# Splitting VectorE functions at their waits for their own results, with a new call order on all engines

**Profile.** One profiled execution on the slowest core, in us unless ns is written; L12 is line 12 of the kernel. 1 busy time (PEld: TensorE's weight loads), 2 busy tenths in 40 slices (PEclk: granted clock), 3 DMA queues, 4 the chain that ended last, 5 costly groups with the idle time before them and its releaser, 6 DMA issues.

```text
span 111.0 us, 2076 instructions; the slowest of 8 cores (109.6 to 111.0 us)
## 1 busy us (share of the span) xinstructions
PE 98.9 (89%) x702; PEld 91.2 (82%) x702; DVE 86.9 (78%) x249; ACT 73.6 (66%) x155; POOL 60.7 (55%) x56
## 2 busy tenths in 40 slices
PE   4998999999999999999999999999999998979000
PEld 4897988997999997999999999999979995756000
DVE  3299267986987967779996896899568799899990
ACT  4332639999997499995769978487996267532000
POOL 4073309579889999980048694003848610551550
PEclk9999999999999999999999999999999999999985
DMA  2989999991000000000000000000001000002005
GB/s 43 276 247 321 303 341 358 344 322 68 0 0 6 3 0 0 0 0 6 0 0 0 6 0 0 0 0 0 9 22 75 0 3 0 0 0 100 0 0 189
DMA packets 3195, 8.44 MB, mean 76 GB/s; under 512 B 360, under 2 KB 624, under 8 KB 2928
## 3 DMA queue, kind: packets, MB, share of 16 engines
q1 hardware_dynamic: 3168, 8.29, 23.1%
q10 hardware_dynamic: 16, 0.01, 0.1%
HBM read 7.25 MB, written 1.05 MB: 75 GB/s over the span
## 4 chain that ended last, share of the span: by engine, by line
PE 62%; DVE 16%; ACT 10%; issue 4%; DMA 2%; POOL 2%; DVEq 0%; POOLq 0%
PE ps L1165 6%; PE ps L1159 6%; PE ps L1160 6%; PE ps L1121 6%; PE ps L1133 5%; PE ps L1132 5%; PE ps L1140 5%; PE ps L1236 3%; PE ps L1022 3%; DVE xr L875 2%; PE ps L1201 2%; DVE z_all L865 2%; DMA a_sb<-in_a_rows 2%; DVE st L830 2%; ACT Wo_hi L394 2%
## 5 line engine op out<-in xcount | busy, mean ns | idle before, releaser
L311 POOL TENSOR_TENSOR h_lo<-h_full,h_hi 128x512 fp32r<-128x512 f32 x16 | 21.1, 1331 | 12.8 <-ACT h_hi L394 12.8
L1159 PE MATMUL ps<-Wo_hi,h_hi 128*128 128x256 f32 x64 | 16.5, 288 | 0.0
L1160 PE MATMUL ps<-Wo_lo,h_hi 128*128 128x256 f32 x64 | 16.1, 281 | 0.0
L788 DVE SCALAR_TENSOR_TENSOR h_full<-h_full,ps 128x512 f32<-128x512 f32 x16 | 10.9, 685 | 4.8 <-ACT h_full L475 4.6
L320 POOL TENSOR_TENSOR place_x<-place_x,rows_sb 128x512 f32<-128x512 f32 (+1 forms) x5 | 5.4, 1078 | 13.5 <-issue 7.4
L1159 PEld LDWEIGHTS ps<-Wo_hi,h_hi 128*128 128x128 f32 x64 | 12.0, 188 | 0.1
L1132 PE MATMUL ps<-Y_hi,W_hi 128*128 128x256 f32 x48 | 12.2, 284 | 0.0
L1160 PEld LDWEIGHTS ps<-Wo_lo,h_hi 128*128 128x128 f32 x64 | 12.1, 188 | 0.0
L1165 PE MATMUL ps<-Wo_hi,h_lo 128*128 128x256 f32 x64 | 12.1, 295 | 0.0
L1133 PE MATMUL ps<-Y_hi,W_lo 128*128 128x256 f32 x48 | 12.0, 282 | 0.0
L470 ACT ACTIVATE h_full<-ps 128x512 f32<-128x512 f32 x16 | 9.3, 599 | 3.5 <-PE ps L1140 3.3
(11 more groups left out here) (131 smaller groups left out, 287.4 us busy)
## 6 DMA issues: line engine op xcount, KB each, us to landing
place_x<-in_x_nodes SPq DMA_DIRECT2D x3, 512.0 KB, 13.1
place_xT<-in_x_cols SPq DMA_DIRECT2D x4, 256.0 KB, 8.1
place_Wo<-in_W_out SPq DMA_DIRECT2D x1, 1024.0 KB, 9.5
xr<-in_x_rows SPq DMA_DIRECT2D x1, 1024.0 KB, 16.6
place_W<-in_W SPq DMA_DIRECT2D x3, 256.0 KB, 5.3
out<-xr SPq DMA_DIRECT2D x3, 256.0 KB, 2.0
w_sb<-in_w SPq DMA_DIRECT2D x1, 512.0 KB, 14.7
rows_sb<-in_rows SPq DMA_DIRECT2D x1, 384.0 KB, 11.9
```

Of the source, the lines that this page charges most:

```text
L311: g_.tensor_sub(h_lo[:, h], h_full[:, h], h_hi[:, h].bitcast(F32)).then_inc(h_lo_s, 1)
L788: v_.scalar_tensor_tensor(h_full[:, h], h_full[:, h], -1.0, ps[:, h], ALU.mult, ALU.max).then_inc(h_elu, 1)
L1159: mm(place, h_hi[:, h, n], Wo_hi[:, h * OT + i], start=h == 0 and i == 0, stop=False)
L1160: mm(place, h_hi[:, h, n], Wo_lo[:, h * OT + i], start=False, stop=False)
```

**Old kernel.**

| what | value |
|---|---|
| measured time, median of 3 | 112.83 us (112.40 to 113.04) |
| time of the profiled execution | 112.79 us |
| its span on the slowest core | 111.0 us |
| spans of the eight cores | 109.6 to 111.0 us |
| granted TensorE clock, mean of each core | 0.971 to 0.983 |
| TensorE busy | 98.9 us (89%) |
| VectorE busy | 86.9 us (78%) |
| ScalarE busy | 73.6 us (66%) |
| GpSimd busy | 60.7 us (55%) |

**Reference program.**

```python
def _gat_heads(x, adj, W, a):
    O = W.shape[-1]
    Wh = jnp.einsum('bnf,hfo->bhno', x, W)
    f1 = jnp.einsum('bhno,ho->bhn', Wh, a[:, :O])
    f2 = jnp.einsum('bhno,ho->bhn', Wh, a[:, O:])
    e = f1[:, :, :, None] + f2[:, :, None, :]
    e = jnp.where(e > 0, e, LEAKY_ALPHA * e)
    e = jnp.where(adj[None, None] > 0, e, NEG_INF)
    attn = jax.nn.softmax(e, axis=-1)
    return jnp.einsum('bhnm,bhmo->bhno', attn, Wh)
...
h = jax.nn.elu(_gat_heads(enc_inputs, adj, W_heads, a_heads))     # 4 heads
h = jnp.transpose(h, (0, 2, 1, 3)).reshape(B, N, -1)
out = jax.nn.elu(_gat_heads(h, adj, W_out[None], a_out[None])[:, 0])
ffn = jnp.maximum(out @ w1 + b1, 0.0) @ w2 + b2
y = ffn + out
mu, var = jnp.mean(y, -1, keepdims=True), jnp.var(y, -1, keepdims=True)
gnn = (y - mu) / jnp.sqrt(var + LN_EPS) * ln_gamma + ln_beta
...
x = _layernorm(x + gnn)
```

**Change tried.** Functions of VectorE that wait on a result which they have just made are cut at that wait, into functions that are called separately: shift_1 into leaky_1, maxima_1 and less_max_1; softmax_1 into sums_1, inverse_z1 and scale_1; sums_2 gives off inverse_z2; o_finish gives off o_minimum; the statistics into partial statistics (stats), join and eps; pt_low and ScalarE's pt_high now do one parity a call. The cells that an otherwise idle memset writes are now one for each use. All lists of calls (DMA queue, GpSimd, ScalarE, VectorE, TensorE) get a new order. Instructions, their sizes and the number of filler matmuls (warm_early, warm_scores: ten calls) stay as they are. The diff, cut to ScalarE's start, the split functions, VectorE's first and last calls, and TensorE's first calls:

```diff
+            wo_high(2)
             pt_copy()
-            wo_high(2)
-            wo_high(3)
             exp_1(2)
             x_high(2)
             h_exps(0, 0)
+            h_ramp(0, 0)
             h_exps(0, 1)
-            h_ramp(0, 0)
-            pt_high(2)
+            pt_high(2, 0)
+            pt_high(2, 1)
             h_high(0, 0)
+            h_ramp(0, 1)
             h_exps(0, 2)
-            h_ramp(0, 1)
-            h_ramp(0, 2)
             h_exps(0, 3)
             h_high(0, 1)
+            h_ramp(0, 2)
+            h_ramp(0, 3)
+            wo_high(3)
             h_high(0, 2)
-            h_ramp(0, 3)
             y_high(1, 0)
             h_high(0, 3)
...
-            def shift_1(u):
-
-                k, e, nmx = UNITS[u][1] * HD, heads_of(e1_all, u), heads_of(nmx1, u)
+            def leaky_1(u):
+
+                e = heads_of(e1_all, u)
+                dve.wait_ge(sm1, steps_1(u, 1))
+                v_.scalar_tensor_tensor(e, e, ALPHA, e, ALU.mult, ALU.max).then_inc(sm1, 1)
+
+            def maxima_1(u):
 
                 if u in F1_ON_PE:
-
                     dve.wait_ge(leaky, u + 1)
                 else:
-                    dve.wait_ge(sm1, steps_1(u, 1))
-                    v_.scalar_tensor_tensor(e, e, ALPHA, e, ALU.mult, ALU.max).then_inc(sm1, 1)
-
                     dve.wait_ge(sm1, steps_1(u, 2))
-                v_.tensor_reduce(nmx, e, axis=X, op=ALU.max, negate=True).then_inc(sm1, 1)
-                if u not in POOL_SHIFTS and u not in ACT_SHIFTS:
-
-                    dve.wait_ge(sm1, steps_1(u, 3))
-                    v_.tensor_add(e, e, nmx.unsqueeze(2).broadcast_to([P, k, N])).then_inc(shifted[0], 1)
-
-            def softmax_1(u):
-                k, e, z = UNITS[u][1] * HD, heads_of(e1_all, u), heads_of(z1, u)
+                v_.tensor_reduce(heads_of(nmx1, u), heads_of(e1_all, u), axis=X, op=ALU.max, negate=True).then_inc(sm1, 1)
+
+            def less_max_1(u):
+
+                k, e, nmx = UNITS[u][1] * HD, heads_of(e1_all, u), heads_of(nmx1, u)
+                dve.wait_ge(sm1, steps_1(u, 3))
+                v_.tensor_add(e, e, nmx.unsqueeze(2).broadcast_to([P, k, N])).then_inc(shifted[0], 1)
+
+            def sums_1(u):
 
                 dve.wait_ge(exp1, u + 1)
-                v_.reduce_sum(z, e, axis=X).then_inc(nm1, 1)
-
+                v_.reduce_sum(heads_of(z1, u), heads_of(e1_all, u), axis=X).then_inc(nm1, 1)
+
+            def inverse_z1(u):
+
+                z = heads_of(z1, u)
                 dve.wait_ge(nm1, N_STEPS * u + 1)
                 v_.reciprocal(z, z).then_inc(nm1, 1)
 
+            def scale_1(u):
+
+                k, e, z = UNITS[u][1] * HD, heads_of(e1_all, u), heads_of(z1, u)
                 dve.wait_ge(nm1, N_STEPS * (u + 1))
                 v_.tensor_mul(e, e, z.unsqueeze(2).broadcast_to([P, k, N])).then_inc(scaled, 1)
...
+            def inverse_z2(j):
+
+                r = run_tiles(j)
                 dve.wait_ge(sm2[j], 2)
                 v_.reciprocal(rz2[:, r], z2[:, r]).then_inc(z2_ready, 1)
 
-            def o_finish(j):
+            def o_minimum(j):
 
                 r = run_tiles(j)
                 dve.wait_ge(o_exp, j + 1)
                 v_.tensor_scalar(o_full[:, r], o_full[:, r], 1.0, -1.0, ALU.min, ALU.add).then_inc(o_min, 1)
+
+            def o_finish(j):
+
+                r = run_tiles(j)
                 dve.wait_ge(o_min, j + 1)
...
-            def statistics(j, ln, before, src, st, mv, ve):
-                r = run_tiles(j)
-                for t in range(r.start, r.stop):
+            def partial_statistics(j, ln, src, st):
+                for t in range(*run_tiles(j).indices(TILES)):
                     last = v_.bn_stats(st[:, t], src(t))
                 last.then_inc(ln, 1)
 
+            def join_statistics(j, ln, before, st, mv):
+
                 dve.wait_ge(ln, before + 1)
-                v_.memset(spare, 0.0)
-                for t in range(r.start, r.stop):
+                v_.memset(spare[:, 3 * j + before:3 * j + before + 1], 0.0)
+                for t in range(*run_tiles(j).indices(TILES)):
                     last = v_.bn_aggr(mv[:, t], st[:, t])
                 last.then_inc(ln, 1)
 
+            def add_eps(j, ln, before, mv, ve):
+
+                r = run_tiles(j)
                 dve.wait_ge(ln, before + 2)
                 v_.tensor_scalar(ve[:, r].unsqueeze(2), mv[:, r, 1:2], EPS, None, ALU.add).then_inc(ln, 1)
...
             setup()
             split_a()
             score_weights_v(0)
-            mask()
             xt_low()
             score_weights_v(1)
             score_weights_v(2)
+            mask()
             f_copy(0)
             spread_f2(0)
+            f_copy(1)
             spread_f2(1)
-            f_copy(1)
             spread_f2(2)
-            shift_1(0)
-            shift_1(1)
+            maxima_1(0)
+            maxima_1(1)
             scores_1(2)
-            softmax_1(0)
-            softmax_1(1)
-            shift_1(2)
+            sums_1(0)
+            inverse_z1(0)
+            leaky_1(2)
+            maxima_1(2)
+            sums_1(1)
+            inverse_z1(1)
+            scale_1(0)
+            scale_1(1)
+            less_max_1(2)
             pt_copy()
             f_copy(2)
-            softmax_1(2)
+            sums_1(2)
+            inverse_z1(2)
+            scale_1(2)
             h_finish(0, 0)
...
             norm_2(1)
             gamma_1(2)
             residual_1(2)
             stats_2(2)
             stats_1(3)
+            join_2(2)
+            join_1(3)
+            eps_2(2)
+            eps_1(3)
             gamma_1(3)
             stats_1(4)
+            join_1(4)
+            eps_1(4)
             residual_1(3)
             gamma_1(4)
             stats_2(3)
             residual_1(4)
+            join_2(3)
             stats_2(4)
+            eps_2(3)
             norm_2(2)
+            join_2(4)
+            eps_2(4)
             norm_2(3)
             norm_2(4)
...
             warm_early(1)
             warm_early(1)
+            warm_scores(1)
             warm_early(1)
             warm_early(1)
-            warm_scores(1)
+            warm_early(1)
             a_spread()
-            warm_scores(1)
             warm_early(1)
             warm_scores(1)
-            warm_early(1)
             first_product(0)
             score_weights_last()
             first_product(1)
@@ -1278,154 +1357,155 @@
             score_terms(1)
             score_spread(0)
             score_spread(1)
+            warm_scores(1)
             score_spread(2)
+            warm_scores(1)
             first_product(2)
             first_product(3)
+            score_terms(2)
             att_transpose(0)
             att_transpose(1)
-            warm_scores(1)
-            score_terms(2)
             score_terms(3)
-            first_attend(0, 1)
             first_attend(0, 0)
             first_attend(1, 0)
```

More of the change, by code:

```diff
@@ L340, in _ @@
             constants()
+            zeros()
             w_low(0)
@@ L351, in _ @@
             h_low(0, 0)
+            h_low(0, 1)
             wo_low(3)
-            h_low(0, 1)
+            h_low(0, 2)
             less_max(3)
-            h_low(0, 2)
+            h_low(0, 3)
+            spread_late_f2(4)
             x_low(2)
-            spread_late_f2(4)
-            h_low(0, 3)
-            add_beta()
             h_low(1, 0)
@@ L368, in _ @@
             h_low(2, 2)
+            add_beta()
+            inverse_1(0)
             h_low(2, 3)
-            inverse_1(0)
             h_low(3, 0)
@@ L436, in pt_high @@
                     act.wait_ge(y_done, FT * T * (c - 2))
-                for odd in range(2):
-                    copy(att_part(u, 0, odd), att_psum(u, odd)).then_inc(pt_hi, 1)
+                copy(att_part(u, 0, odd), att_psum(u, odd)).then_inc(pt_hi, 1)
             def pt_copy():
@@ L575, in _ @@
             y_high(1, 1)
+            x_high(3)
             exp_1(3)
             h_exps(1, 0)
-            x_high(3)
             h_ramp(1, 0)
-            pt_high(3)
+            w_copy(0, 0)
             h_exps(1, 1)
+            w_copy(0, 1)
+            pt_high(3, 0)
+            h_ramp(1, 1)
+            pt_high(3, 1)
+            h_high(1, 0)
             h_exps(1, 2)
-            h_ramp(1, 1)
-            w_copy(0, 0)
             h_ramp(1, 2)
-            h_high(1, 0)
-            w_copy(0, 1)
             h_exps(1, 3)
@@ L598, in _ @@
             h_exps(2, 0)
+            o_exps(0)
             exp_1(4)
-            o_exps(0)
+            h_ramp(2, 0)
             h_exps(2, 1)
-            h_ramp(2, 0)
-            pt_high(4)
+            ot_copy(0)
             h_ramp(2, 1)
-            ot_copy(0)
+            h_exps(2, 2)
             w_copy(1, 0)
-            h_exps(2, 2)
-            h_exps(2, 3)
             h_ramp(2, 2)
@@ L613, in _ @@
             h_high(2, 1)
+            h_high(2, 2)
+            pt_high(4, 0)
+            h_exps(2, 3)
```

(274 more changed lines are left out.)

68 lines of the change are left out of this document (23 added, 45 removed).

**Outcome.** The kernel now needs 1.9% more time.

The changed kernel takes 115.00 us (median of 4 runs, 114.80 to 115.33), the kernel before 112.69 us (4 runs, 112.40 to 113.04): a ratio of 1.0186, 95% interval 1.0155 to 1.0217. The profiled execution took 114.89 us, its slowest core 113.1 us. Medians here are over all runs of a kernel, while the ratios leave disturbed runs out, so the two need not divide exactly.

A forecast was written before the change was run, and what follows sets the result against it. TensorE was taken to bound the long middle, full from 60 to 78 us, so gain could come only outside it. The terms 0.7 + 0.4 + 0.5 = 1.6 us led from 112.8 to 111.2 us, range 109.7 to 112.8.

The forecast's parts named there:

- three terms: Gains forecast: 0.7 us ahead of the first product, 0.4 us in the dip from 78 to 84, 0.5 us in VectorE's tail.
- The first step: Kernel start: xT_lo ahead of the mask and moved fillers let TensorE start the first product sooner; gain 0.7 us.
- The second step: Dip from 78 to 84 us: about 1.2 us of TensorE slack; relu(1) and o_finish(1) come forward, 0.4 us credited.
- The third step: VectorE tail, 96 to 104 us: splits partly hide waits between partial statistics and their join; gain 0.5 us.
- The way in which it could turn: Full middle: TensorE waits some 2.5 us for a later h_high, h_low or copy, leaving 113.7 us; slower had chance 0.09.

**Why the prediction was wrong.**

The prediction was 111.2 us, faster by 1.4%; the kernel came out at 115.0 us, slower by 1.9%.

**The main cause.** The new order let GpSimd's x_low(1), a subtraction of 128x1024, start 0.03 us ahead of VectorE's scale_1(2), a product of 128x512 that TensorE's transposes of unit 2 need; before it started 0.29 us behind it. Whichever of the two starts first holds up the other: x_low(1) takes 2.82 us when it is behind and 2.35 ahead; now scale_1(2) took 2.87 us instead of 0.88, and the transposes waited 2.0 us for it. On some cores the granted clock then fell to 0.50 (1.2 GHz, the lower of its two levels) for some 3.7 us of running matmuls, 2.2 us more, and the slowest core sets the time. With a single wait that lets x_low(1) start behind scale_1(2), the rest of the new order unchanged, scale_1(2) took 0.69 us, and the ratio to the kernel before went from 1.019 to 0.987.

The price of the held instruction follows the wait of TensorE, read from the profiled execution of each kernel, on its cores without a low clock behind that point:

| what was changed | scale_1(2) took | TensorE waited | median span |
|---|---|---|---|
| the new order alone | 2.9 us | 2.0 us (0.4 to 0.5 where it ran slow ahead) | 110.8 (again 110.8 on another chip) |
| one ScalarE call put back | 1.40 us | 1.05 us | 109.9 |
| x_low(1) in four pieces | 1.25 us | 0.4 us | 109.3 |
| x_low(1) starts behind scale_1(2) | 0.69 us | none | 108.9 |

The step of the prediction that failed is that it put nothing against the change in the stretch from 22 to 32 us: ahead of the full middle it counted only a gain of 0.7 us. There the new order cost 1.9 us by the held instruction (110.8 to 108.9) and 2.2 us more on the slowest cores by the low clock (113.0 to 110.8).

That the idle TensorE brings the low clock behind it is less firm than the hold. With TensorE's wait filled by matmuls that nothing needs and VectorE still held, the profiled execution had no low clock and its slowest span was 111.1 us instead of 113.1. Over ten executions of each on one chip, 5 of 80 cores took 112.5 us or more with the filler and 25 of 80 without, and the median time fell by 1.0 us, not by 2.2.

These spans are of single profiled executions. With x_low(1) starting later it was the fastest of four, so what the rest of the change gives back is better read from the ratio: 1.3% or 1.5 us (0.6 to 2.3), where the slowest spans, 111.0 before and 109.0, say 2.0. That this comes near the forecast gain of 1.6 us is luck: its three terms measured -0.2, 0.2 and about 1.3 us, where 0.7, 0.4 and 0.5 were put.

The Trainium skill states the hold in SBUF — State Buffer, section "Who interferes with whom": a VectorE instruction with two SBUF inputs contends with a GpSimd instruction that reads SBUF, and whoever issues first holds the shared port pair for the whole instruction. The rows agree: x_low(1) in four pieces held scale_1(2) for 0.55 us, in one piece for 2.2 us.

**What made them meet.** ScalarE's wo_high(2) was moved ahead of its pt_copy. That let GpSimd run wo_low(2), the spread of unit 3 and x_low(1) sooner (median start of x_low(1) over the cores 24.20 us before, 23.96 after), and scale_1(2) hardly moved (23.91 and 23.98). With that one call put back scale_1(2) got ahead again, and the kernel took 112.62 us, ratio 0.994. The prediction followed when each engine's calls become ready, and never laid VectorE's and GpSimd's instructions over each other in time, though the profile of before had the evidence: x_low(1) at 2.82 us there, beside 2.43 us for the same shape later.

**The first step, 0.7 us from starting the first product sooner,** failed in two ways. It was read from core 7, whose first product started at 9.01 us, where the median of the eight cores was 7.77 us; the other cores had little to gain. The mask, 1.04 us on that core, took 0.19 us on six others and 0.48 us on one. There it began 0.10 us behind an instruction of GpSimd and ended with it (7.84 and 7.79 us), so most of the 1.04 us was a hold too:

```profile
6.70 1.09 POOL L279 TENSOR_TENSOR W_lo<-place_W,W_hi 128x512 fp32r<-128x512 f32 x1 [0.30 <-ACT W_hi L394]
```

The second way: GpSimd's zeros() was moved to the front, where its two memsets stand beside VectorE's cast of the identity's first columns: 1.78 us instead of 0.17. The low part of the first row values started at 3.94 us instead of a median of 3.03, and the first product at a median of 8.00. No run put zeros() back alone, but the rows show it on every core. By the start of the first product this step lost 0.2 us on the median core and gained 1.0 us on the slowest.

**The second step, 1.2 us of slack between 78 and 84 us and 0.4 us of it credited,** was mis-sized. It took 37 matmuls, where the pace before gives 46, for idle time. But TensorE was busy for 5.75 of these 6.00 us, so the slack was 0.25 us; the count is low because 14 of the 37 are those of the feed-forward network, of which 8 keep TensorE busy for 1.9 us, 0.24 us each, where the split products start 0.12 us apart. The 46 of the changed kernel are other work, which stands there because it is late. With the overlap taken away, cores 4 and 7 fill the stretch with 38 and 37. Core 4:

```profile
78.00:84.00 6.00, 6.00 (x38) 5.51 (x37) 4.91 (x11) 5.35 (x12) 4.57 (x5) 1.00 0.13 46
```

That gave some 0.2 us: the last copy of the fourth chunk's projection then started at 88.70 us (median over the cores), before at 88.93.

**The third step, 0.5 us in the VectorE tail,** had the right sign and the wrong reason. The waits between statistics and their join are not all hidden: the chain that ended last had two of 0.38 to 0.39 us before, and has one of 0.39 us now. More of the gain seems to come from work moved forward. Windows of core 4, the kernel before:

```profile
78.00:88.00 10.00, 9.74 (x67) 8.98 (x66) 7.48 (x20) 6.71 (x17) 7.14 (x7) 1.00 0.08 29
88.00:110.30 22.30, 12.35 (x69) 9.37 (x66) 18.27 (x73) 7.00 (x20) 6.53 (x10) 0.87 0.10 36
```

The changed kernel with x_low(1) starting behind scale_1(2), core 4:

```profile
78.00:88.00 10.00, 10.00 (x72) 9.51 (x70) 8.29 (x27) 6.74 (x16) 7.80 (x7) 1.00 0.08 28
88.00:109.00 21.00, 11.97 (x65) 8.97 (x63) 16.64 (x71) 6.74 (x20) 6.11 (x9) 0.88 0.10 38
```

Behind 88 us VectorE is busy 16.64 us instead of 18.27, 1.6 us less, and 0.8 us of that now stands ahead of 88 us (8.29 instead of 7.48); its idle time did not shrink (4.4 us, the span less the busy time, against 4.0). The step's size was about 1.3 us on this core (21.0 against 22.3 us behind 88) where 0.5 was put. No run took this step alone.

**The way in which it could turn** was named as a TensorE wait of some 2.5 us in the full middle, for a copy or low part that comes later. The size was near, but the place and the cause were others: it was ahead of the full stretch, and the call that TensorE waited for was ready in time and held by another engine. The chance of 9% given to slower was too small for a change that moves nearly every call of five engines.

**What to carry to other kernels.**

Before calls are moved, lay VectorE's and GpSimd's instructions over each other: an instruction that is on the critical path must not start just behind a long one of the other engine. A gap of 0.3 us between the two starts was all that kept this kernel from the loss. Where GpSimd has idle time, as here, one wait or shorter instructions cost it nothing. And read a start from all cores, since the slowest one may only have had its data late.

**What was not expected of the hardware.**

A hole of 2.0 us in TensorE's work was followed by the lower clock (0.50) on three cores of one profile and on five of another, and the cores of one execution fell into three groups. On cores 3, 5 and 7 the low clock began at about 23 us, ahead of the hole; what brought it there is open. It came so too on three cores of the kernel with one ScalarE call put back, where no such hole followed. With 1.5 us of small matmuls in the hole, the profile has all eight cores at 1.00 from 18 to 42 us.

With the old order and TensorE kept waiting 2.6 to 2.8 us for scale_1(2), the profiled execution had all eight cores at a granted clock of 0.81 from about 37 us to the end, and the kernel took 124.23 us. In its three other executions only two neighbouring cores each were slow (mean clock 0.84 to 0.85, spans of 121.6 to 122.5 us), and the other six ended at 112.2 to 115.2 us. The Trainium skill, TensorE: Matmul & The Clock Gate, section "Seeing it yourself", knows this value: a peak-current limiter that takes a whole die to 13/16 of the clock once three of its cores run dense matmuls. The value agrees (0.81). The reach does not in those three executions, where by the mean clocks it was two cores and not the four of a die. What brings it, when the kernel before kept a mean clock of 0.959 or more on every core on the same chip, no run here shows.
